# A window-attention block: the MLP's output store moves from SyncE's queue to ScalarE's, one step later

**Trace summary.** The page is one execution under the profiler, slowest core; times in us unless marked ns, Lnnn a source line. Parts: engine busy times, 40 slices in busy tenths (PEclk is TensorE's granted clock), DMA queues, the critical chain, the costliest instruction groups (busy, mean ns, idle before and its releaser), DMA issues.

```text
span 1109.3 us, 30059 instructions
## 1 busy us (share of the span) xinstructions
PE 967.1 (87%) x11162; PEld 498.2 (45%) x11162; DVE 893.9 (81%) x1897; ACT 725.8 (65%) x1073; POOL 796.8 (72%) x1033
## 2 busy tenths in 40 slices
PE   2899999999999999999999999999759887887750
PEld 2455555555555555555555555555413222222210
DVE  1699999999999999999999999999712666666665
ACT  0666666666666666666666666666349878878750
POOL 4588888888888888888888888888510555545555
PEclk9999999999999999999999999999869988889875
DMA  5122222222222222222222222222132555555543
GB/s 45 51 59 66 62 68 74 62 72 71 62 65 77 62 65 79 62 64 79 60 65 80 60 66 79 60 65 61 39 98 95 199 194 191 201 200 199 193 155 145
DMA packets 71571, 104.07 MB, mean 94 GB/s; under 512 B 20708, under 2 KB 22148, under 8 KB 71428
## 3 DMA queue, kind: packets, MB, share of 16 engines
q1 hardware_dynamic: 70868, 102.14, 30.3%
q0 software_dynamic: 176, 0.02, 0.1%
q10 hardware_dynamic: 384, 0.00, 0.0%
HBM read 51.04 MB, written 34.28 MB: 77 GB/s over the span
## 4 chain that ended last, share of the span: by engine, by line
PE 48%; DVE 14%; DMA 12%; ACT 12%; issue 10%; SPq 2%; POOL 1%; DVEq 0%; POOLq 0%; ACTq 0%
PE bank L274 14%; DMA placed<-root_scratch 12%; PE bank L339 6%; PE bank L331 6%; PE bank L294 6%; PE bank L317 5%; PE bank L324 4%; DVE PT L407 4%; ACT r_a L394 4%; DVE smax L456 4%; ACT r_a L396 4%; PE bank L622 3%; DVE Y L687 2%; PE bank L630 1%; PE bank L289 1%
## 5 line engine op out<-in xcount | busy, mean ns | idle before, releaser
L541 POOL TENSOR_SCALAR placed<-kn,const_sb 128x512 f32<-128x512 f32 x512 | 344.3, 695 | 2.3 <-DVE kn L498 2.3
L274 PE MATMUL bank<-placed,PT 128*32 128x144 f32 x4096 | 154.6, 292 | 22.7 <-DVE PT L407 6.0
L519 POOL TENSOR_TENSOR o_sum<-OT 128x256 f32<-128x256 f32 x128 | 94.0, 734 | 109.6 <-DVE OT L439 109.6
L699 POOL TENSOR_SCALAR placed<-placed,chan 128x512 f32<-128x512 f32 x64 | 49.4, 773 | 153.2 <-DVE placed L680 153.2
L274 PEld LDWEIGHTS bank<-placed,PT 128*32 128x32 f32 x4096 | 117.7, 111 | 87.7 <-issue 60.6
L651 ACT ACTIVATE placed<-bank,fc_b 128x1024 f32<-128x1024 f32 x128 | 135.5, 1113 | 15.6 <-PE bank L622 15.5
L294 PEld LDWEIGHTS bank<-placed,qm 128*32 128x32 f32 x4096 | 104.0, 109 | 80.1 <-issue 80.1
L294 PE MATMUL bank<-placed,qm 128*32 128x128 f32 x4096 | 138.4, 276 | 0.0
L622 PE MATMUL bank<-m_x,w 32*128 32x512 f32 x512 | 114.5, 753 | 17.1 <-DMA m_x<-x_scratch 9.4
L530 POOL TENSOR_SCALAR qm<-qn,rows_scale 128x512 f32<-128x512 f32 x128 | 87.4, 696 | 25.6 <-DVE qn L486 23.2
L630 PE MATMUL bank<-placed,w 128*32 128x512 f32 x512 | 78.9, 691 | 25.9 <-DVE placed L674 25.9
(11 more groups left out here) (105 smaller groups left out, 1875.0 us busy)
## 6 DMA issues: line engine op xcount, KB each, us to landing
X<-x SPq DMA_DIRECT2D x64, 256.0 KB, 2.7
placed<-v_sb SPq DMA_DIRECT2D x512, 32.0 KB, 2.0
x_scratch<-x SPq DMA_DIRECT2D x64, 256.0 KB, 2.2
m_x<-x_scratch SPq DMA_DIRECT2D x64, 256.0 KB, 6.7
placed<-root_scratch SPq DMA_DIRECT2D x64, 256.0 KB
y<-Y SPq DMA_DIRECT2D x64, 256.0 KB, 6.4
root_scratch<-root SPq DMA_DIRECT2D x11, 64.0 KB
const_sb<-constants SPq DMA_DIRECT2D x1, 639.5 KB
```

What stands on the lines that cost most here:

```text
L274: mm = nc.tensor.matmul(bank[32 * g:32 * g + 32, 6 + n // 2, (n % 2) * VW:(n % 2 + 1) * VW], PT[:, st * 128 + g * 32:st * 128 + g * 32 + 3 ...
L519: nc.gpsimd.tensor_tensor(o_sum[:, half * 256:(half + 1) * 256].rearrange("p (w n) -> p w n", n=N), o[:, 0], o[:, 1], ALU.add).then_inc(S[ ...
L541: last = nc.gpsimd.tensor_scalar(kblk[:, v % 2, :, j * N:(j + 1) * N], kn[:, v % 2, :].rearrange("p (w m) -> p w m", m=N), cst["c_mask_row ...
```

**Starting point.**

- time, median of 3 runs: 1111.71 us
- profiled execution: 1111.29 us, span 1109.3 us
- busy over the span: PE 87%, DVE 81%, ACT 65%, POOL 72%
- chain that ended last: PE 48%, DVE 14%, DMA 12%, ACT 12%
- DMA placed<-root_scratch in that chain: 12% of the span
- y<-Y, 64 issues of 256 KB, issue to landing: 6.4 us
- m_x<-x_scratch, 64 issues of 256 KB, issue to landing: 6.7 us
- X<-x, 64 issues of 256 KB (attention stage), issue to landing: 2.7 us

**Computes.**

```python
a = shifted_window_attention(x, ...)            # 4x4 windows, shift 8, 4 heads of 8
x = x + layernorm(a, norm1_g, norm1_b)
h = gelu(x @ fc1_w.T + fc1_b) @ fc2_w.T + fc2_b # hidden width 128
x = x + layernorm(h, norm2_g, norm2_b)
```

**Change tried.** The store of y for a step is issued by ScalarE, at the end of its step t, for the tile t-12; SyncE issued it at the end of its step t, for the tile t-11. It still waits for the same semaphore of the transposes and signals the same one to VectorE. ScalarE's list of MLP steps is longer by the steps that the last stores need.

```diff
@@ mlp_loads (SyncE)
-            if on(t, MLP_LAG + 1):
-                u = (v - MLP_LAG - 1) % 2
-                wait(eng, "y_ready", t - MLP_LAG)
-                eng.dma_start(y_steps[bass.ds(t - MLP_LAG - 1, 1)].rearrange("o p f -> (o p) f"), Y[:, u, :]
-                              ).then_inc(S[f"y_out{u}"], 16)
@@ mlp_act (ScalarE), at the end
+            if on(t, MLP_LAG + 2):
+                u = (v - MLP_LAG - 2) % 2
+                wait(eng, "y_ready", t - MLP_LAG - 1)
+                eng.dma_start(y_steps[bass.ds(t - MLP_LAG - 2, 1)].rearrange("o p f -> (o p) f"), Y[:, u, :]
+                              ).then_inc(S[f"y_out{u}"], 16)
@@ block.scalar
-            schedule(act, lambda k, v: mlp_act(act, k, v), MLP_UNROLL, 2)
+            schedule(act, lambda k, v: mlp_act(act, k, v), MLP_UNROLL, MLP_LAG + 2)
```

**Effect.** The edit hardly moved the run time (+0.42%).

The changed kernel took 1115.53 us (median of 9 runs, 1113.26 to 1118.36) against 1111.06 us before (median of 9 runs): ratio 1.0042, 95% interval 1.0029 to 1.0055. It is slower by 4.5 us; 1088 us had been predicted. Its profiled execution has a span of 1111.9 us, 2.6 more than before.

What follows compares the result with a forecast made beforehand. The prediction took VectorE's waits for m_r loads (57.0 us) to set the MLP pace, with ScalarE limiting the gain. About four steps of six at 0.6 us, 24 us over ten blocks and a tail, gave 1088 us, between 1067 and 1112.

Steps and rivals of the forecast that it cites:

- 2.15 us leave the ring: MLP stage, transposes to next m_r issue: with the store off SyncE, this stretch leaves the three-step chain, 0.7 us per step.
- The 0.6 us that the prediction counted for each of four steps in six: MLP steps not already bound by ScalarE and TensorE: 2.4 us a block, over ten blocks and a tail 24 us.
- a DMA share of 0.55 read as room: MLP stage queue: DMA engines busy only 0.55, so m_r may land sooner without 256 KB of y ahead.
- The strongest way to the other side: Store issued after ScalarE's square: slow landing near 6.4 us stalls transposes 1 to 2 us in many steps; held unlikely.
- A queue of its own should land the store in 3 to 4 us: Store of y on ScalarE: expected landing time, against the old 6.4 us; the reason a stall was held unlikely.
- the 1125 us of that case: Whole kernel: time expected near 1125 us if the store's slow landing stalled the transposes and ate the gain.
- what caps the gain: ScalarE in the MLP stage: about 19 us of work in six steps of 24.4 us, 21 with six store issues.

**Why the prediction was wrong.**

**The main cause: the pace of the MLP stage is set by how fast its transfers drain, and the change moves none of them faster.** Each step moves 768 KB in three transfers of 256 KB: the load of the MLP's input (m_x), the load of the broadcast 1/sigma rows (m_r) and the store of the output (y). The m_r load is one transfer of four source rows, each repeated over 32 partitions; while it runs, the 16 DMA engines are busy 0.26 and move 102 GB/s, which is 2.6 us for its 262,144 bytes. The other two together, 512 KB at some 400 GB/s, take 1.3 us. By this estimate a step lasts some 3.9 us, whoever issues the store of y; 3.8 are measured between two stores of the kernel before. Six steps last 24.4 us in the kernel before, so this floor is most of the stage, and the rest lies around the root computation. What shows the cause is a change of the load's shape alone: with three Y buffers and the store on ScalarE, cutting the one m_r load into four loads of one source row each took the kernel from 1113.4 to 1077.2 us, with the same bytes in as many packets of data. A busy share of 0.26 is that of four engines out of 16, and the small packets in the traces say the same: 60 more for each step with four loads, 12 more when the one load reads 128 distinct rows, as 4, 16 and 4 times 16 engines would leave them. The Trainium skill, "DMA: Bandwidth & Descriptors", section "Why a DMA increments its semaphore by 16 and not by 1", says that a transfer is spread over the largest number of engines, at most 16, that divides the outermost dimension of both of its sides; that is 4 for the one load, 16 for each of the four, and the runs agree. The Trainium skill, same page, section "Issuing engines are not separate DMA queues", says that transfers issued from different engines end up on the same 16 DMA engines and that a second issuer only saves issue time; with three Y buffers and the store one step late, 1115.6 us on SyncE and 1113.4 on ScalarE agree that there is no large gain in it. No run changed the m_r load in the kernel with the store on SyncE, so what moving the store is worth beside a fast m_r load is open.

**The step that failed: 2.15 us leave the ring.** The prediction read the chain as a ring over three steps (m_r load 8.97 us, multiply, transposes, store on SyncE, next m_r issue) and took 2.15 us out of it at a fixed duration of the load. The order was read rightly: with the change the next m_r load is issued right behind the multiply. But the 8.97 us were not a latency. With a third Y buffer, so that nothing else stood in the way, the load took 11.04 us, the multiply waited 57.7 us for it in all, as in the kernel before (57.0), and the time was 1113.4 us. The 0.6 us that the prediction counted for each of four steps in six, 24 us in all, came to nothing.

**The step that misled: a DMA share of 0.55 read as room.** It is the mean of a stretch at 0.26 and one near 1.0. Half-microsecond windows would have shown it before the prediction.

**The risk that was named, and its size.** The strongest way to the other side was that the store, issued later, would keep its Y buffer too long. That did happen: the transposes wait 31.6 us for it with the change and 0.3 us before. "A queue of its own should land the store in 3 to 4 us" was mis-sized: it landed in 5.4 us, since it shared its engines with the slow load; with the m_r load spread out it took 3.0. The loss stayed small because the wait for the store mostly stands in for the wait for m_r (32.7 instead of 57.0 us), not beside it: 4.5 us in all and not the 14 that the 1125 us of that case meant. A third Y buffer removed this wait and gave back 2.1 us by the medians (ratios 1.0042 and 1.0028, whose intervals overlap).

**What stays open: some 3 us.** Two kernels issue m_r ahead of the store with hardly a wait for a Y buffer: three buffers with the store on ScalarE (1113.4 us), the same on SyncE (1115.6 us). Both are slower than the kernel before. The windows of the 3 us in which ScalarE computes a root and SyncE stands before its store are a hint (the last two numbers are the busy share of the 16 DMA engines and GB/s), in the kernel before

```profile
987.20:990.20 3.00, 1.72 (x20) 0.49 (x12) 2.35 (x6) 2.92 (x5) 1.37 (x2) 1.00 0.55 195
1011.70:1014.70 3.00, 1.72 (x20) 0.49 (x12) 2.35 (x6) 2.94 (x4) 1.35 (x2) 1.00 0.56 184
```

and with the change

```profile
986.80:989.80 3.00, 1.72 (x18) 0.73 (x12) 2.55 (x6) 2.84 (x4) 1.55 (x2) 0.68 0.38 145
1012.00:1015.00 3.00, 2.35 (x18) 0.74 (x12) 1.91 (x6) 2.84 (x4) 2.04 (x2) 0.50 0.38 147
```

The engines that issue run further ahead, reach the root's wait with less left in the queues, and the DMA engines move 145 instead of 190 GB/s there. 45 GB/s over 3 us are 135 KB, at the stage's mean of 195 GB/s 0.7 us for each of ten roots, more than the gap. In such windows of the kernel with three buffers and the store on SyncE the rate is 97 to 107 GB/s. All this is a reading of the traces, not shown by a run: the store moved ahead of the root computation raised the rate there to 168 GB/s and the time stayed at 1116.0 us.

**What held.** ScalarE was named as what caps the gain, with about 19 to 21 us of work in six steps. Once the m_r load was fast, ScalarE was the busiest engine with 18.38 of 20 us, six steps lasted 20.7 and 21.2 us, and the kernel took 1077 us. That ScalarE alone caps it there was not tested; the chain also runs through VectorE (41%) and TensorE (25%). In the measured outcome this cap played no part, since no gain came near it.

**What to carry to other kernels.**

The time from issue to landing in a chain is no latency until the same transfer has been seen landing faster: where transfers stand in a queue, issuing one 2.1 us earlier made it take 2.1 us longer. Look at the DMA share in windows shorter than a transfer; a floor at a quarter with a low rate points to one transfer on few engines, and its access pattern (an outer dimension of 4) is what to change, not who issues it or when. When an issue is moved later, count the buffers that its landing frees, and look for a long wait of the issuing engine that it now falls behind: with the store one step late on SyncE it stood behind the wait for the root in every sixth step, and two Y buffers gave 1139.1 us, three 1115.6.

**What the runs showed of the hardware that was not expected.**

- One load of 256 KB with four outer rows, each broadcast over 32 partitions, ran at 102 GB/s with the DMA engines busy 0.26; in four loads of 64 KB, each landed in 2.6 us, and the kernel took 1077.2 instead of 1113.4 us. Reading each of four rows 32 times was as good as reading 128 distinct rows (1077.2 and 1075.9 us).
- A slow load on some engines also delays the transfers beside it: the store of y from ScalarE's own queue landed in 5.5 us beside the one slow load and in 3.0 us beside the four fast ones (three Y buffers in both).
- A store on SyncE's queue that stood behind SyncE's wait for the root in every sixth step cost 29 us with two buffers (1139.1 us against 1110.3 before on the same chip), though it moved the same bytes and landed as soon after its issue (6.5 us in both); around the root the DMA engines were busy 0.10 at 29 GB/s.
- The number of small packets in a trace (under 512 B) fits one for each DMA engine that takes part in a load: 60 more for each step when the one load became four, 12 more when it read 128 distinct rows. So it can tell on how many engines a transfer ran.
